# Transposing the attention input on TensorE, and building M2Z before the first stage

**Profile.** The page is one execution under the profiler, slowest core; times in us unless marked ns, Lnnn a source line. Parts: engine busy times, 40 slices in busy tenths (PEclk is TensorE's granted clock), DMA queues, the critical chain, the costliest instruction groups (busy, mean ns, idle before and its releaser), DMA issues.

```text
span 5375.6 us, 75520 instructions; the slowest of 8 cores (5355.4 to 5375.6 us)
## 1 busy us (share of the span) xinstructions
PE 4782.4 (89%) x24962; PEld 2097.3 (39%) x24962; DVE 731.9 (14%) x1394; ACT 1557.8 (29%) x5058; POOL 69.7 (1%) x101
## 2 busy tenths in 40 slices
PE   1654799999999999999999999999999999999999
PEld 0321344434444444344444443444444434444443
DVE  2300111001111110011111100111111001111110
ACT  0011233333333333333333333333333333333332
POOL 0000000000000000000000000000000000000000
PEclk9577899999999999999999999999999999999999
DMA  6079978787777787877777878877778787777776
GB/s 125 13 138 193 232 235 253 224 252 237 231 229 231 234 254 223 253 238 229 233 227 235 254 224 251 237 231 231 229 234 255 222 254 238 228 232 223 225 244 211
DMA packets 651491, 1201.99 MB, mean 224 GB/s; under 512 B 91856, under 2 KB 91872, under 8 KB 650992
## 3 DMA queue, kind: packets, MB, share of 16 engines
q1 hardware_dynamic: 614400, 1090.62, 68.0%
q0 software_dynamic: 36720, 106.56, 8.1%
HBM read 1150.97 MB, written 67.11 MB: 227 GB/s over the span
## 4 chain that ended last, share of the span: by engine, by line
PE 83%; DMA 7%; DVE 5%; issue 2%; ACT 2%; SPq 0%; DVEq 0%; POOL 0%; ACTq 0%; POOLq 0%
PE POUT L423 67%; PE PMM L444 5%; PE PMM L305 5%; DMA WSTR<-w_arr 5%; PE POUT L347 2%; PE PMM L396 2%; DVE STATS L361 1%; DVE XRES L355 1%; PE PMM L299 1%; PE PMM L212 1%; DMA w_bf<-WSTR 1%; ACT L376 1%; DVE XHF L285 1%; ACT XHF L290 1%; DMA EYEF<-eye_h 1%
## 5 line engine op out<-in xcount | busy, mean ns | idle before, releaser
L423 PE MATMUL POUT<-WSTR,HC 128*128 128x512 bf16 x16384 | 3793.5, 386 | 159.7 <-DMA WSTR<-w_arr 159.4
L423 PEld LDWEIGHTS POUT<-WSTR,HC 128*128 128x128 bf16 x16384 | 1542.4, 99 | 2047.0 <-issue 283.1
L453 ACT ACTIVATE HC<-PMM 128x256 bf16<-128x256 f32 x4096 | 1240.8, 390 | 2862.4 <-PE PMM L444 2859.5
L275 DVE TENSOR_SCALAR XHA<-XRES,STATS 128x1024 bf16<-128x1024 f32 x64 | 52.0, 813 | 3958.9 <-ACT STATS L270 3886.9
L444 PE MATMUL PMM<-XTF,M2Z 32*128 32x256 bf16 x4096 | 344.3, 284 | 4.4 <-ACT HC L453 1.8
L396 PE MATMUL PMM<-EYEF,XHF 128*128 128x128 f32 x512 | 116.3, 391 | 252.3 <-ACT XTF L400 232.9
L305 PE MATMUL PMM<-XTA,W_INS 128*128 128x256 bf16 x2048 | 270.4, 275 | 72.4 <-DMA XTA<-XHA 72.4
L444 PEld LDWEIGHTS PMM<-XTF,M2Z 32*128 32x128 bf16 x4096 | 121.8, 91 | 452.1 <-issue 444.9
L267 ACT ACTIVATE STATS<-STATS,CONSTS 128x1 f32<-128x1 f32 x128 | 37.7, 294 | 786.7 <-DVE STATS L265 786.3
L347 PE MATMUL POUT<-W_OUT,YBF 128*128 128x512 bf16 x1024 | 232.2, 380 | 0.0
L305 PEld LDWEIGHTS PMM<-XTA,W_INS 128*128 128x128 bf16 x2048 | 180.2, 98 | 122.4 <-issue 73.5
(11 more groups left out here) (46 smaller groups left out, 576.0 us busy)
## 6 DMA issues: line engine op xcount, KB each, us to landing
WSTR<-w_bf SPq DMA_DIRECT2D x496, 2048.0 KB, 11.2
XRES<-x_in POOLq DMA_DIRECT2D x32, 1024.0 KB, 8.9
WSTR<-w_arr POOLq DMA_DIRECT2D x16, 2048.0 KB, 24.9
w_bf<-WSTR SPq DMA_DIRECT2D x16, 2048.0 KB, 16.1
y_out<-XRES POOLq DMA_DIRECT2D x32, 1024.0 KB, 9.8
XTA<-XHA SPq DMA_TRANSPOSE x512, 3.8
WSTR<-w_inT POOLq DMA_DIRECT2D x1, 2048.0 KB, 20.0
W_OUT<-w_outT POOLq DMA_DIRECT2D x1, 2048.0 KB, 30.6
```

Of the source, the lines that this page charges most:

```text
L423: (lambda i, cc, sl, po, tb, eh: (lambda e: e.matmul(POUT[2 * tb + eh][:, :], HC[po][:, tb * TB:(tb + 1) * TB], WSTR[sl][:, cc * D + eh * ...
L453: (lambda pap, hpo: (lambda e: e.activation(HC[hpo][:, :], pap, AF.Gelu)))(pap, i % 8),
```

**Starting point.**

| | value |
|---|---|
| two timed runs | 5372.11 and 5577.83 us (median 5474.97) |
| the profiled execution's own time | 5377.43 us |
| its span (slowest core) | 5375.6 us |
| granted TensorE clock, mean | 0.931 to 0.934 |
| PE busy | 4782.4 us (89%) |
| ACT busy | 1557.8 us (29%) |
| DVE busy | 731.9 us (14%) |
| POOL busy | 69.7 us (1%) |

**Reference program.**

```python
x = x + attn(layernorm(x))     # h = x @ w_in.T + b_in
                               # state = sigmoid(a) * state + b * h   (over time)
                               # y @ w_out.T + b_out
x = x + ffn(layernorm(x))      # y = einsum('btri,hrij->bthrj', xr, rail_maker)
                               # z = einsum('bthrj,hrkj->bthrk', y, rail_up_proj)
                               # gelu(z) @ w_cproj.T     (16384 -> 1024)
```

**Change tried.** The normalised attention input XHA becomes float32 and is transposed by TensorE, with VectorE copying each result out of PSUM. At a boundary the order on TensorE is: XHF block 0, XHA of the next stage (both blocks), XHF block 1. All share the four PMM banks. The building of M2Z, with its loads, now stands right behind the setup, ahead of the loads of x for stages 1 and 2 and of the first two converting loads. The setup's own instructions are the same, only no longer in functions.

```diff
-    XHA = [sb(f"XHA{i}", [128, D], BF16) for i in range(2)]
+    XHA = [sb(f"XHA{i}", [128, D], F32) for i in range(2)]
...
         gelu_preload()
-        pe_trF()
+        pe_tr((0,), XHF, "XHF", XTF, "XTFd", "scalar")
         if tr_next:
-            dma_tr_next()
+            pe_tr((0, 1), XHA, "XHA", XTA, "XTAd", "vector")
+        pe_tr((1,), XHF, "XHF", XTF, "XTFd", "scalar")
...
+    def pe_tr(tbs, XH, hk, XT, xk, evac):
+        for k, (tb, dc) in enumerate((t, d) for t in tbs for d in range(NDC)):
             j, sl = k % 4, (k // 4) % 2
             dst = PMM[j][:, TS + sl * 128: TS + (sl + 1) * 128]
             S.emit("tensor",
+                   (lambda tb, dc, dst, XH: (lambda e: e.transpose(
+                       dst, XH[tb][:, dc * 128:(dc + 1) * 128], EYEF[:, :])))(tb, dc, dst, XH),
+                   reads=(f"{hk}{tb}", "EYEF"), writes=(f"PMM{j}",))
+            if evac == "scalar":
+                S.emit("scalar",
+                       (lambda tb, dc, dst, XT: (lambda e: e.copy(
+                           XT[:, dc * TS + tb * TB: dc * TS + (tb + 1) * TB], dst)))(tb, dc, dst, XT),
+                       reads=(f"PMM{j}",), writes=(f"{xk}{dc}_{tb}",))
+            else:
+                S.emit("vector",
+                       (lambda tb, dc, dst, XT: (lambda e: e.tensor_copy(
+                           XT[:, dc * TS + tb * TB: dc * TS + (tb + 1) * TB], dst)))(tb, dc, dst, XT),
+                       reads=(f"PMM{j}",), writes=(f"{xk}{dc}_{tb}",))
...
     x_load(0)
-    emit_setup_loads()
-    setup_consts()
     x_load(1)
...
         if st == 0:
-            dma_tr_next()
+            pe_tr((0, 1), XHA, "XHA", XTA, "XTAd", "vector")
             if nst > 1:
                 ln1_for(1)
         attn_a(st, seq_pos, nst)
         attn_b(xbuf, st + 1 < nst)
-        if st == 0:
-            m2_gen()
         ffn(st, xbuf)
```

More of the change, by code:

```diff
@@ L160, in build_nc @@
     tot = 16 * len(setup_loads)
[L162 to L173, removed]
-            S.emit("vector",
[L175 to L227, removed]
@@ new lines, in build_nc @@
+    for dst, src, buf in setup_loads:
+        S.emit("gpsimd", (lambda d, s: (lambda e: e.dma_start(d, s)))(dst, src),
+               reads=(), writes=(buf,), sem="DSET", inc=16, force_token_val=tot)
+    S.emit("scalar", lambda e: e.activation(AVEC[:, :], CONSTS[:, 0:8], AF.Sigmoid),
+           reads=("CONSTS",), writes=("AVEC",))
+    S.emit("vector", lambda e: e.tensor_mul(BBIN[:, :], CONSTS[:, 8:16], CONSTS[:, 16:24]),
+           reads=("CONSTS",), writes=("BBIN",))
+    S.emit("vector", lambda e: e.memset(ABC[:, :], 1.0), writes=("ABC",))
@@ new lines, in build_nc @@
+    for ec in range(NDC):
+        S.emit("vector",
+               (lambda ec: (lambda e: e.tensor_scalar(
+                   ABC[:, ec * TS:(ec + 1) * TS], ABC[:, ec * TS:(ec + 1) * TS],
+                   AVEC[:, ec:ec + 1], None, ALU.mult)))(ec),
+               reads=("ABC", "AVEC"), writes=("ABC",))
+    S.emit("vector", lambda e: e.memset(M2Z[:, :], 0.0), writes=("M2Z",))
+    S.emit("vector", lambda e: e.tensor_mul(BBINROW[:, :], BROW[:, :], BINROW[:, :]),
+           reads=("BROW", "BINROW"), writes=("BBINROW",))
@@ new lines, in build_nc @@
+    for eh in range(2):
+        S.emit("tensor",
+               (lambda eh: (lambda e: e.matmul(
+                   POUT[0][:, :], ONES[0:1, 0:128], BROW[0:1, eh * 512:(eh + 1) * 512],
+                   start=True, stop=True)))(eh),
+               reads=("ONES", "BROW"), writes=("POUT0",))
+        S.emit("vector",
+               (lambda eh: (lambda e: e.tensor_copy(
+                   BB[:, eh * 512:(eh + 1) * 512], POUT[0][:, :])))(eh),
+               reads=("POUT0",), writes=("BB",))
@@ new lines, in build_nc @@
+    for dc in range(NDC):
+        S.emit("vector",
+               (lambda dc: (lambda e: e.tensor_mul(
+                   W_INS[:, dc * D:(dc + 1) * D], WSTR[0][:, dc * D:(dc + 1) * D],
+                   BB[:, :])))(dc),
+               reads=("WSTR0", "BB"), writes=("W_INS",))
+    for h in range(4):
+        S.emit("gpsimd",
+               (lambda h: (lambda e: e.dma_start(
+                   STG_M[:, :], maker_h[:, h * 2048:(h + 1) * 2048])))(h),
+               reads=(), writes=("STG_M",), sem="DSTG_M", inc=16)
+        S.emit("gpsimd",
+               (lambda h: (lambda e: e.dma_start(
+                   STG_U[:, :], up_h[:, h * 4096:(h + 1) * 4096])))(h),
+               reads=(), writes=("STG_U",), sem="DSTG_U", inc=16)
+        for r in range(64):
+            pi = r % 2
+            S.emit("tensor",
+                   (lambda h, r, pi: (lambda e: e.matmul(
+                       PMM[pi][0:32, 0:64],
+                       STG_M[0:16, r * 32:(r + 1) * 32],
+                       STG_U[0:16, r * 64:(r + 1) * 64],
+                       start=True, stop=True)))(h, r, pi),
+                   reads=("STG_M", "STG_U"), writes=(f"PMM{pi}",))
+            g = r % 8
+            g2, sub = g // 2, g % 2
+            half, hp = h // 2, h % 2
+            slot = ((r // 8) * 2 + sub) * 2 + half
+            rr = g2 * 32
+            cc0 = slot * 128 + hp * 64
+            S.emit("vector",
+                   (lambda pi, rr, cc0: (lambda e: e.tensor_copy(
+                       M2Z[rr:rr + 32, cc0:cc0 + 64], PMM[pi][0:32, 0:64])))(pi, rr, cc0),
+                   reads=(f"PMM{pi}",), writes=("M2Z",))
@@ L388, in dma_tr_next @@
                        sem="DTR", inc=16, force_token_val=tot)
-    def pe_trF():
-        for k in range(2 * NDC):
-            tb, dc = k // NDC, k % NDC
+    def pe_tr(tbs, XH, hk, XT, xk, evac):
+        for k, (tb, dc) in enumerate((t, d) for t in tbs for d in range(NDC)):
             j, sl = k % 4, (k // 4) % 2
```

**Effect.** New time over old: 1.0111, so slower.

The changed kernel is a little slower: the ratio of its times to those of the kernel before is 1.0111, 95% interval 1.0095 to 1.0127. With the kernel before at 5372 to 5379 us, the changed one takes 5426 to 5437 us. The bare medians, 5915.22 and 5496.2 us, are of no use here, as in many executions of both kernels, and in the profiled one of the changed kernel on cores 0 to 3, one die ran at a lower clock for a time. The rows after are therefore of core 4, on the other die. Its span is 5430.5 us and its mean clock 0.944.

A forecast was written before the change was run, and what follows sets the result against it. The prediction took TensorE to bound the kernel wherever the change acts, except in the first 600 us. From 5375 us, 40 gained early and 85 added over 31 boundaries gave about 5420 us, range 5380 to 5485.

The forecast's parts named there:

- the DMA transposes were free in the steady state: At the 31 boundaries: DMA transposes held nothing up in the steady state, so moving them repays nothing there.
- the price of 16 transposes: At each boundary on TensorE: 0.25 us each, adding 4.0 us, or near 5 if VectorE's copies set the pace.
- its net of 2.7: At each of 31 boundaries: about +2.7 us after the clock's repayment, +85 us in all.
- the clock's give-back: Behind each boundary's gap: transposes use up the slow clock, about 4 us of FFN work runs at full, returning 2 us.
- the 40 us of the prologue: Before the first FFN: M2Z built ahead of the first attention stage starts it near 252 instead of 293 us.
- The rival of the forecast: At boundaries: VectorE's evacuations pace transposes at 0.38 us, slow clock lasts as long behind; 5525 us; slower by over 2%: 0.16.

**Why the forecast of the size was close and its reasons only half right.**

**The main cause of the measured outcome.** The kernel became 1.1% slower because each of 31 boundaries now has 16 more float32 transposes in TensorE's own order, behind a gap of 7.2 us and ahead of the FFN, on the engine that sets the end. They put off the FFN by 3.76 us and lengthened a stage from 153.61 to 156.96 us, 104 us over 31 boundaries. With those transposes left out, a stage took 153.63 us and the kernel 5322 us. With them done twice, it took 160.80 us and the kernel 5546 to 5553. Against the 104 us stand the first 300 us. The first large matmul of the FFN moved from 293.1 to 248.2 us, with one longer boundary already ahead of it, so 48 us were gained without it. Together that is +56 us on the profiled cores, whose spans differ by 55; the timed runs differ by 59, as 5375 against 5434 us. Forecast were 5420, from -40 and +85.

**Right: the DMA transposes were free in the steady state.** The forecast said that moving them repays nothing there. The stage without any XHA transpose was as long as with DMA ones, to 0.02 us.

**Too high: the price of 16 transposes.** The forecast had 4.0 us, or near 5 if the copies set the pace, and its net of 2.7 behind 2 given back stands for 4.7. At one boundary the 16 took 4.13 us, and the way to the first small matmul grew by 3.76 us on average. Neither the half clock nor the copies alone set their pace. Four PSUM banks are used in turn, and a transpose waits until its bank has been through a transpose and a copy: 0.99 us at half clock, 0.84 at full, of which the copy is 0.29 in both. With the gap filled by other matmuls and the clock at full, 16 took 3.43 us, so the half clock adds 0.04 us to each.

**Mis-sized: the clock's give-back.** This is the step that failed. The forecast had the transposes use up the half-speed time behind the gap, so that about 4 us of FFN work would run at full clock and give about 2 us a boundary back; net +2.7 us. Measured were 0.41 us back and +3.35 net (means of 30 stages), 20 us more over 31 boundaries. The granted clock did rise early, 7.3 us behind the table load of Gelu instead of 10.6. Then it fell again, to 0.50, from 905.3 to 908.7 us, while the large matmuls ran. They had 3.6 us at half clock on average before the change and 2.9 after, and over the whole stage the clock was at half for 13.7 us before and 13.5 after: next to nothing of it was used up.

Two runs tell this second low stretch from a rest of the gap's. With the transposes doubled it stood further back, at 27 of 30 boundaries, and nothing came back. With the gap filled by other matmuls, so that the clock was at full throughout it, it still came at 17 of 30 boundaries. Where it stayed away, time did come back: those stages took 154.5 us against 156.3 with the gap filled. On one core of the run with only the transposes moved, nine stages without the stretch, and without a wait for weights, took 155.3 us against 157.0. What makes the clock fall there stays open.

A second error lay in the same term. Of the 5.5 us between the last transpose and the rise of the clock before the change, about 2.1 were the 8 small matmuls. These keep the pace of Gelu on ScalarE (8 in 2.32 us at the boundaries shown, before and after), and at most boundaries their stretch took 2.1 us at half clock and 1.9 at full. So at most the 3.4 us of large matmuls could have been repaid, with 1.7 us.

That the net of a boundary came out near is in part luck: the price was 0.9 us too high and the give-back 1.6 us too high. The two errors go against each other.

The page "TensorE: Matmul & The Clock Gate" of the Trainium skill describes, in its section "A second HAM failure mode: psum-queue depth-cycling", a kernel in which TensorE pauses briefly between groups that cycle through PSUM banks, and the clock oscillates. The traces here agree as far as they go: the clock fell from 1.00 to 0.50 behind transposes and small matmuls that cycle through four PMM banks and wait for copies. No run here took that cycling away, so its part is argued and not shown.

**Right in its path, but its sum slipped and its reason was half of it: the 40 us of the prologue.** The forecast had M2Z built until 198 us, then 15 us of normalisation and transposes and 34 of attention. These add up to 247 us, and it wrote 252. Measured were 197 and, with the longer boundary of stage 0, 248.2. It put the gain down to building M2Z ahead of the first attention stage. With only that done, the first FFN came 27.7 us earlier and the kernel took about 5350 us. With only the transposes moved to TensorE it came 42.3 us earlier, and with both 44.9. What stood in the way was the order of SyncE's queue. Before, the 16 DMA transposes waited there behind the first stores of converted weights, and those for a converting load of 35 us; the queue issued the transposes only from 96.9 us on, 1.2 us and more for each. On TensorE they wait for nothing but the normalisation. M2Z on the same engine then fits in either place, within 3 us. The forecast read this wait in the chain and still credited the other half of the change.

**The rival of the forecast** was 0.38 us for each transpose, from VectorE's copies, and a slow clock as long as before behind them: 5525 us. The first half is refuted: the transposes took 0.26 us each and a copy 0.29, and no row of the kernel before shows 0.38. The second half nearly came true for the large matmuls (2.9 us at half clock instead of 3.6), and it is why the time lies above the forecast.

The section "Rules for kernel authors" of the page "VectorE: DVE Perf Modes" of the Trainium skill says to transpose 128x128 on TensorE where a PSUM destination will do, and the table of its section "The three transpose paths" gives, for bf16, 390 ns on TensorE and 1309 ns by DMA. The single durations here agree in kind, with float32 on TensorE: 421 to 448 ns at half clock against 1.2 us and more in the queue. But the better kernel of those timed with its work complete is the one that keeps the DMA transposes and builds M2Z early, at 0.9952 of the kernel before. The slower path cost nothing where nobody waited for it, and the faster one was put on the engine that everything waits for.

**What to carry to other kernels.**

Moving work to a faster engine pays only where something waited for it: in this kernel the DMA transposes were waited for once, in the prologue, and 31 times they were free. Before counting a gap on the busiest engine as room, look at the order: work behind the gap doesn't fill it. No run here put these transposes into the gap itself. And in this kernel the slow clock behind the gap was no budget that added transposes used up; see what runs at half clock, and whether it is bound by the clock at all.

When a change has two parts that remove the same wait, time each alone: 28 and 42 us added up to 45.

**What the runs showed of the hardware that was not expected.**

- The granted clock fell from 1.00 to 0.50 while TensorE had been working without a gap of more than a fraction of a microsecond: in the profiled core of the changed kernel at 29 of 30 boundaries, for 3.4 us, behind the float32 transposes and small matmuls. It cost about 1.7 us where it could be compared (154.5 and 156.3 us a stage, with the gap filled).
- It rose to 1.00 while TensorE ran nothing but float32 transposes (with the transposes doubled, by 1077 us after 1072.2).
- TensorE's float32 transposes of 128x128 profit little from the full clock when they are copied out one by one through four banks: 0.26 us each at half clock, 0.21 at full.
- 16 DMA transposes of 128x128 bf16 hold SyncE's queue for 23 us in stage 0, and for 27 us at a later boundary (from 1075.1 us, before).
